# Two-layer GATv2 kernel: the left and right linear products in two passes, and layer 2's batch norm and PReLU applied after PE's transposes

### Which function is being tuned?

```python
def gatv2(x, src, dst, eattr, Wl, Wr, We, att, b, n):
    xl = x @ Wl
    xr = x @ Wr
    xj = xl[src]
    h = leaky_relu(xj + xr[dst] + eattr @ We, 0.2)
    logits = h @ att
    m = segment_max(logits, dst, n)
    ex = exp(logits - m[dst])
    alpha = ex / segment_sum(ex, dst, n)[dst]
    return segment_sum(xj * alpha[:, None], dst, n) + b

x0 = x
h = layernorm(x)
h = gatv2(h, ..., Wl1, Wr1, We1, att1, b1)
h = prelu(bn_train(h, g1, beta1), a1)      # the norm and PReLU that the diff moves
h = gatv2(h, ..., Wl2, Wr2, We2, att2, b2)
h = prelu(layernorm(x) + bn_train(h, g2, beta2), a2)
x = x0 + h
x = x + moe(layernorm(x))
```

### What does the change do?

The right products move to a pass of their own, after the 50 left ones. The transposed input must live until then: it stays in `H`, whose rows are no longer needed once they are transposed. In layer 2 PE transposes the centred `H` directly, without POOL's copy; ACT applies scale, shift and Relu twice, once as they are and once with both signs turned, per half of a block, and DVE adds the negative part times minus the slope. The per-feature scale and shift come from four more transposes at the start of the stage. DVE copies `XL` out in layer 2 and clears `H` in both layers, a chunk after the last `XR` copy of its ten blocks. SP loads layer 2's parameter rows behind the table's stores.

```diff
@@ tiles
-        hT = Es
+        hT = H[:, :, 0:2 * PB]
+        hT_neg = Es[:, :, :, :].rearrange("p s g n -> p s (g n)")
@@ sp, behind the stores of the table
-                if l:
-                    sp.wait_ge(s_feat, NB // 2)
-                for i, v in enumerate((b_d, g_d, beta_d)):
...
+                if l:
+                    sp.wait_ge(s_bn_col, 1)
+                for i, v in enumerate((b_d, g_d, beta_d)):
@@ pool
-                for c in range(CH):
-                    if l:
-                        with pool.Fori(0, CB // 2) as turn:
...
-                    g.memset(chunk(Hn, c), 0.0).then_inc(s_cleared, 1)
@@ act
+                if l:
+                    act.wait_ge(s_bn_col, 1)
+                    for k in range(NB):
+                        s = k % 2
+                        act.wait_ge(s_tp, NB + k + 1)
+                        if k >= 2:
+                            act.wait_ge(s_hT, NB + k - 1)
+                        for c in range(2):
+                            half = slice(c * PB, (c + 1) * PB)
+                            a.activation(hT[:, k, half], ps[:, 4 + s, half], ACT.Relu, bias=bn_col[:, 2 + c:3 + c], scale=bn_col[:, c:c + 1])
+                            ins = a.activation(hT_neg[:, s, half], ps[:, 4 + s, half], ACT.Relu, bias=bn_neg[:, 2 + c:3 + c], scale=bn_neg[:, c:c + 1])
+                        ins.then_inc(s_bn_h, 1)
@@ pe
+                if l:
+                    pe.wait_ge(s_bn, 1)
+                    for i, row in enumerate((scale_row, rows[:, 2, :])):
+                        for c in range(2):
+                            mm = t.transpose(ps[:, 6, (2 * i + c) * P:(2 * i + c + 1) * P], row[:, c * P:(c + 1) * P], ident[:, :])
+                    mm.then_inc(s_bn_T, 1)
                 pe.wait_ge(s_wext, l + 1)
-                for k, j in periods(pe, NB, 2, 1):
+                for k in range(NB + 1):
                     if live(k, 0, NB):
                         if reused(k, 0, 2) or l:
                             pe.wait_ge(s_hT, l * NB + k - 1)
-                        pe.wait_ge(s_staged, l * NB + k + 1)
-                        transposed(j, s_tp)
+                        if l == 0:
+                            pe.wait_ge(s_staged, k + 1)
+                        for c in range(2):
+                            rows_in = H[0:PB, k, c * P:(c + 1) * P] if l else staged[0:PB, k % 2, c * P:(c + 1) * P]
+                            mm = t.transpose(ps[:, 4 + k % 2, c * PB:(c + 1) * PB], rows_in, ident[0:PB, 0:PB])
+                        mm.then_inc(s_tp, 1)
                     if live(k, 1, NB):
-                        s = (j - 1) % 2
+                        s = (k - 1) % 2
                         pe.wait_ge(s_hT, l * NB + k)
                         if reused(k, 1, 2) or l:
                             pe.wait_ge(s_xl, l * NB + k - 2)
-                            pe.wait_ge(s_xr, l * NB + k - 2)
-                        for h in range(2):
-                            for c in range(2):
-                                mm = t.matmul(ps[0:PB, 2 * s + h, 0:W], hT[:, s, c, :], Wlr[:, c, h * W:(h + 1) * W], start=c == 0, stop=c == 1)
+                        for c in range(2):
+                            mm = t.matmul(ps[0:PB, s, 0:W], hT[:, k - 1, c * PB:(c + 1) * PB], Wlr[:, c, 0:W], start=c == 0, stop=c == 1)
                         mm.then_inc(s_lin, 1)
...
+                for k in range(NB):
+                    s = k % 2
+                    if k >= 2:
+                        pe.wait_ge(s_xr, l * NB + k - 1)
+                    for c in range(2):
+                        mm = t.matmul(ps[0:PB, 2 + s, 0:W], hT[:, k, c * PB:(c + 1) * PB], Wlr[:, c, W:2 * W], start=c == 0, stop=c == 1)
+                    mm.then_inc(s_lin_r, 1)
@@ dve
-                    for t, j in periods(dve, NB // 2, 5, 2):
...
+                    for k in range(NB + 1):
+                        if k < NB:
+                            s = k % 2
+                            dve.wait_ge(s_bn_h, k + 1)
+                            v.scalar_tensor_tensor(hT[:, k, :], hT_neg[:, s, :], neg_slope[:, :], hT[:, k, :], ALU.mult, ALU.add).then_inc(s_hT, 1)
+                        if k:
+                            dve.wait_ge(s_lin, NB + k)
+                            v.tensor_copy(XL[0:PB, k - 1, 0:W], ps[0:PB, (k - 1) % 2, 0:W]).then_inc(s_xl, 1)
...
+                for k in range(NB):
+                    xr_out(l, k)
+                    if k % CB == CB - 1:
+                        v.memset(chunk(Hn, k // CB), 0.0).then_inc(s_cleared, 1)
@@ dve, end of layer 1
+                if l == 0:
+                    v.tensor_scalar(neg_slope[:, :], slope[:, :], -1.0, None, ALU.mult).then_inc(s_bn, 1)
+                    dve.wait_ge(s_bn_T, 1)
+                    v.tensor_copy(bn_col[:, :], ps[:, 6, 0:4 * P:P])
+                    v.tensor_scalar(bn_neg[:, :], ps[:, 6, 0:4 * P:P], -1.0, None, ALU.mult).then_inc(s_bn_col, 1)
```

More of the change, by code:

```diff
@@ L17 @@
 from contextlib import ExitStack
-from itertools import chain
 import concourse.bass as bass
@@ L163, in program @@
         staged = mk
-        hT = Es
+        hT = H[:, :, 0:2 * PB]
+        hT_neg = Es[:, :, :, :].rearrange("p s g n -> p s (g n)")
+        bn_col = sb("bn_col", [P, 4])
+        bn_neg = sb("bn_neg", [P, 4])
+        neg_slope = sb("neg_slope", [P, 1])
         Srow = sb("Srow", [P, 2, G, P])
@@ L311, in program @@
         s_we = sem("s_we")
-        s_feat = sem("s_feat")
-        s_in_link = sem("s_in_link")
+        s_bn = sem("s_bn")
+        s_bn_T = sem("s_bn_T")
+        s_bn_col = sem("s_bn_col")
+        s_bn_h = sem("s_bn_h")
         s_rows = sem("s_rows")
@@ L323, in program @@
         s_staged = sem("s_staged")
+        s_lin_r = sem("s_lin_r")
         s_tp, s_hT, s_lin, s_xr, s_xl = (sem(n) for n in ("s_tp", "s_hT", "s_lin", "s_xr", "s_xl"))
@@ L389, in program, with blocks_by_chunk @@
         SORT_LINKS = 2 + SC
-        def blocks_by_chunk(engine, l):
-            if l:
-                yield from periods(engine, NB, 2, 1)
-                return
+        def blocks_by_chunk(engine):
             for c in range(CH):
@@ L460, in _ @@
                     sp.dma_start(XR[PB + j:PB + j + 1, :, :], WeB[0:1, j:j + 1, :].to_broadcast([1, NB, W])).then_inc(s_we, 16)
-                if l:
-                    sp.wait_ge(s_feat, NB // 2)
-                for i, v in enumerate((b_d, g_d, beta_d)):
-                    sp.dma_start(rows[:, i, :], v.partition_broadcast(P)).then_inc(s_rows, 16)
-                sp.dma_start(slope[:, :], a_d.partition_broadcast(P)).then_inc(s_rows, 16)
                 if l == 0:
@@ L474, in _ @@
                         sp.dma_start(xl_v[a:b_, c * CB:(c + 1) * CB], XL[a:b_, c * CB:(c + 1) * CB]).then_inc(s_table, 16)
+                if l:
+                    sp.wait_ge(s_bn_col, 1)
+                for i, v in enumerate((b_d, g_d, beta_d)):
+                    sp.dma_start(rows[:, i, :], v.partition_broadcast(P)).then_inc(s_rows, 16)
+                sp.dma_start(slope[:, :], a_d.partition_broadcast(P)).then_inc(s_rows, 16)
                 sp.wait_ge(s_edges_out, 16 * 6)
@@ L593, in _ @@
                                          edge_slot[0:PB, :], None).then_inc(s_sort_put, 16)
[L596 to L602, removed]
             pool.wait_ge(s_src_out, 32)
@@ L673, in _ @@
                     act.wait_ge(s_stairs, 1)
-                for k, j in blocks_by_chunk(act, l):
-                    if l == 0 and j == 0 and isinstance(k, int) and 0 < k < NB:
+                for k, j in blocks_by_chunk(act) if l == 0 else ():
+                    if j == 0 and isinstance(k, int) and 0 < k < NB:
                         root(ln_rstd, k // CB, k // CB + 1)
@@ L679, in _ @@
                         s = j % 2
[L680 to L683, removed]
+                        act.wait_ge(s_tp, k + 1)
+                        act.sem_inc(s_tick)
+                        a.activation(hT[:, bass.ds(k, 1), :], ps[:, 4 + s:5 + s, 0:2 * PB], ACT.Copy).then_inc(s_hT, 1)
                     if live(k, 1, NB):
                         s = (j - 1) % 2
-                        act.wait_ge(s_lin, l * NB + k)
+                        act.wait_ge(s_lin, k)
                         act.sem_inc(s_tick)
-                        a.activation(XL[0:PB, bass.ds(k - 1, 1), :], ps[0:PB, 2 * s:2 * s + 1, 0:W], ACT.Copy).then_inc(s_xl, 1)
+                        a.activation(XL[0:PB, bass.ds(k - 1, 1), :], ps[0:PB, s:s + 1, 0:W], ACT.Copy).then_inc(s_xl, 1)
+                if l:
[10 more added lines that the diff above has]
+                        ins.then_inc(s_bn_h, 1)
                 act.wait_ge(s_stairs, 1)
@@ L833, in node_sum @@
                 return t.matmul(ps[:, 0, 0:D], ones[0:PB, :], srcv[0:PB, bass.ds(b_, 1), 0:D], **flags)
-            def transposed(j, done):
-                for c in range(2):
-                    mm = t.transpose(ps[:, 4 + j % 2, c * PB:(c + 1) * PB],
```

(23 more changed lines are left out.)

### Where does the old version spend its time?

One profiled execution on the slowest core, in us unless ns is written; L12 is line 12 of the kernel. 1 busy time (PEld: TensorE's weight loads), 2 busy tenths in 40 slices (PEclk: granted clock), 3 DMA queues, 4 the chain that ended last, 5 costly groups with the idle time before them and its releaser, 6 DMA issues.

```text
span 3816.3 us, 93462 instructions
## 1 busy us (share of the span) xinstructions
PE 3277.7 (86%) x16822; PEld 2535.6 (66%) x16823; DVE 2947.4 (77%) x9953; ACT 2614.8 (69%) x9033; POOL 1938.9 (51%) x1958
## 2 busy tenths in 40 slices
PE   3899999999999998796999999999999724599994
PEld 2688888888888886574666666666666424366662
DVE  4489999999999998785999999999999888211112
ACT  1399999999999997535999999999998513111210
POOL 1176666666666663035767677677775024311110
PEclk9999999999999999898999999999999955699997
DMA  5255555555555553007666666666665272221215
GB/s 134 71 140 133 134 133 133 132 134 134 134 134 133 133 133 78 11 0 167 151 144 148 145 145 149 145 146 147 146 146 121 54 166 79 57 89 53 81 55 145
DMA packets 306982, 449.91 MB, mean 118 GB/s; under 512 B 53204, under 2 KB 244869, under 8 KB 306922
## 3 DMA queue, kind: packets, MB, share of 16 engines
q0 software_dynamic: 94336, 246.64, 25.5%
q1 hardware_dynamic: 212586, 202.64, 22.5%
HBM read 399.01 MB, written 49.76 MB: 118 GB/s over the span
## 4 chain that ended last, share of the span: by engine, by line
PE 18%; ACT 12%; issue 11%; DVE 6%; ACTq 2%; DVEq 1%; SPq 1%; DMA 1%; POOL 1%; POOLq 0%
PE ps L1009 6%; PE ps L999 6%; ACT ETs L722 4%; PE ps L879 3%; ACT Es L710 2%; PE ps L913 2%; ACT resc L724 1%; ACT old_min L735 1%; ACT mpos L746 1%; ACT zs L704 1%; ACTq L698 1%; DVE zs L1280 1%; PE ps L889 1%; POOL tok_buf L644 1%; DVE H L1464 1%
## 5 line engine op out<-in xcount | busy, mean ns | idle before, releaser
L630 POOL DMA_INDIRECT xj<-xl_table,src_step x1760 | 1717.5, 976 | 808.0 <-PE ps L879 439.2
L879 PE MATMUL ps<-xj,Es 128*125 128x256 f32 x3520 | 944.2, 390 | 83.7 <-ACT Es L710 77.9
L913 PE MATMUL ps<-XR,ST 128*128 x3520 | 928.5, 387 | 80.3 <-issue 45.9
L1280 DVE CUSTOM_DVE_ANT_0 zs<-zs,att_relu 128x256 f32<-128x256 f32 x1760 | 846.1, 481 | 4.5 <-ACT zs L704 2.0
L879 PEld LDWEIGHTS ps<-xj,Es 128*125 128x125 f32 x3520 | 596.9, 187 | 284.0 <-ACT Es L710 112.8
L913 PEld LDWEIGHTS ps<-XR,ST 128*128 128x128 f32 x3520 | 603.3, 191 | 152.8 <-issue 105.5
L1303 DVE TENSOR_TENSOR zs<-xj,ps 128x514 f32<-128x514 f32 x880 | 603.1, 685 | 15.2 <-DMA xj<-xl_table,src_step 7.5
L704 ACT ACTIVATE zs<-zs 128x512 f32<-128x512 f32 x880 | 545.4, 620 | 90.7 <-issue 77.6
L1255 DVE SCALAR_TENSOR_TENSOR H<-H,resc,ps 125x256 f32 x880 | 421.1, 479 | 115.6 <-issue 67.7
L722 ACT ACTIVATE ETs<-mk,new_min 125x256 f32<-125x256 f32 x880 | 447.1, 508 | 41.6 <-DVE new_min L1271 33.9
L1271 DVE CUSTOM_DVE_ANT_0 mk<-mpos,ps,old_min 125x256 f32<-125x256 f32 x880 | 420.5, 478 | 48.3 <-ACT mpos L746 11.6
(11 more groups left out here) (241 smaller groups left out, 4351.5 us busy)
## 6 DMA issues: line engine op xcount, KB each, us to landing
dst_b<-dst_rows SPq DMA_DIRECT2D x880, 128.0 KB
xj<-xl_table,src_step POOLq DMA_INDIRECT x1760
XR<-in_L_ffn_w SPq DMA_DIRECT2D x16, 1024.0 KB, 7.7
ST<-ea_rows SPq DMA_DIRECT2D x880, 2.0 KB
xl_table<-XL SPq DMA_DIRECT2D x10, 1124.4 KB
tok_buf<-mpos SPq DMA_DIRECT2D x1, 7838.5 KB
XR<-tok_buf SPq DMA_DIRECT2D x8, 899.5 KB
y_tok<-mpos SPq DMA_DIRECT2D x1, 6144.0 KB
```

The source lines that it names most:

```text
L630: g.indirect_dma_start(xj[:, s, u, :], None, xl_table[l], bass.IndirectOffsetOnAxis(src_step[:, u, k:k + 1], 0)).then_inc(s_xj[s], 16)
L879: mm = t.matmul(ps[0:PB, 6, 0:D], Es[:, s, u, :], xj[:, r, u, 0:D], start=u == 0, stop=u == G - 1)
L913: mm = t.matmul(ps[:, 2 * s + u, 0:W], ST[:, r, u * P:(u + 1) * P], XR[:, bass.ds(blocks[j], 1), :].rearrange("p o w -> p (o w)"), start=T ...
L1280: return v.tensor_tensor_reduce(zs[:, s, u, 0:D], zs[:, s, u, 0:D], att_relu[:, :], 1.0, zs[:, s, u, D:W], ALU.mult, ALU.add, nlog[:, r, u ...
```

### What were the times without the change?

| | |
|---|---|
| profiled execution | 3818.44 us, span 3816.3 us |
| busy over the span | PE 86%, DVE 77%, ACT 69%, POOL 51% |
| layer 1, linear stage | first ACT copy 67.22 us, last PE product ends 174.85 us |
| layer 2, scale row (DVE L1380) ends | 1616.34 us |
| layer 2, first PE transpose | 1620.41 us |
| one block of the layer norm's input (DVE L1204) and its statistics (L1131) | 0.42 us each |
| POOL clear of ten blocks of `H` (L622) | 2.23 us, five in each layer |
| granted PE clock | 1.00 from 1640 to 1730 us, 0.69 to 1740, 0.50 to 1750, 0.62 to 1760 |

### What was predicted before the run?

The linear stages were taken as bound by PE; layer 2 was to gain 3 to 4 us plus about 2 from the clock, layer 1 some 2, about 7 us less in sum: 3812.5 us, range 3800 to 3826.

### Did it help?

Run time stayed within half a per cent, up by 0.20%.

The changed kernel takes 3826.64 us (median of 20 runs, 3821.33 to 3830.41) beside 3818.91 us for the kernel before (20 runs, 3814.84 to 3821.29). The ratio is 1.0020, 95% interval 1.0013 to 1.0027: slower by about 8 us, where about 7 us less had been forecast. Its profiled execution has a span of 3827.2 us, 10.9 us more than before.

The account below looks back on a forecast made before the run.

Parts of the forecast that it names:

- the gap: Layer 2, behind the last product: 29 us to the first gathered rows, to go as stores run under two passes.
- three terms of the sum: Forecast times of the right passes with clears, of the left passes, and about 2 us gained from PE's clock.
- The clears: Right pass, clears of H now on DVE: about 3 us added to 50 products of 0.91 us in layer 2.
- the left passes: Layer 2: about 1.6 us per block, ending near 1702; layer 1: 1.05 us a block with four pauses, ending near 134.
- the clock: Ahead of layer 2's loop: PE's clock no longer falls to 0.50 in the gap, about 2 us gained.
- The chain: Layer 2's left pass: every second block chained through product, transpose, ACT, DVE's add and four handovers, 3.25 us.
- the handovers: Layer 2's left pass: four handovers between engines in the chain, about 0.4 us in all.
- ACT's term: Layer 2's left pass: four biased activations of 125 columns per block, perhaps 0.33 us each overlapped, 1.35 us in the chain.
- strongest way to a slower kernel: Layer 2's first pass: ACT's operations don't overlap, handovers longer, 2.0 us a block, about 3832 us; slower had chance 0.15.

### Why was the prediction wrong?

**The main cause.** The change closes the gap that it aims at, and gives back more than that in two places. The ten clears of the state were moved from GpSimd to DVE, between the copies on which PE's right pass waits: with these clears alone put back on GpSimd the kernel went from 1.0020 of the time before to 0.9973, 17 to 18 us less. And batch norm and PReLU by ACT, as built with two buffers, made layer 2's left pass a chain in which each engine waits for the one before it: with a third buffer and PE's transposes one block further ahead it took 0.9985, with the input back on DVE alone 0.9987, about 12 us either way. With the clears on GpSimd and the input on DVE together it took 0.9932, 26 us less than the kernel before. So splitting the products into two passes does not bring the loss. Nor is it shown to bring much: 17 of the 26 us came in the kernel before from SP's order alone, its parameter loads moved behind the table's stores (0.9950), and the intervals of the two runs, 0.9933 to 0.9967 and 0.9916 to 0.9949, overlap.

**The gap was read rightly, its cause only in part.** The prediction said that the 29 us between layer 2's last product (1728.6 us) and the first use of gathered rows (1757.7 us) would go, since the stores would run under the passes. They did: in the changed kernel that first use waits 2.00 us for PE and for no transfer. But it gave the credit to the two passes. With only SP's parameter loads moved behind the stores, the kernel before took 0.9950 (17 us less), and the gap shrank to 15.4 us. About half of the gap was the order of one queue. That order is part of the diff, and the prediction did not price it apart.

**The step that failed: three terms of the sum.** The clears were put at 3 us in each right pass and cost 8, the left passes were put too low by 7 us in all, and 2 us were counted for the clock that gave at most a half. Forecast and trace, by parts of the stages (layer 1 from its first left product, layer 2 from the variance row on DVE; the forecast's own times, less these starts in the kernel before):

| part | forecast, us | changed kernel, us |
|---|---|---|
| layer 1, left pass | 66.4 | 68.4 |
| layer 1, right pass to the end of the last clear | 51.0 | 54.8 |
| layer 1, from there to the first use of gathered rows | 2.5 | 3.7 |
| layer 2, start and left pass | 88.9 | 93.5 |
| layer 2, right pass to its last product | 48.0 | 51.6 |
| layer 2, from there to the first use | 4.0 | 6.8 |

Both stages together were forecast 5 us shorter than before and came out 13 us longer. Of these 18 us some 11 are the right passes, the clears and the restart of the loop, in both layers, and 7 are the left passes.

**The clears.** The prediction gave each right pass "about 3 us for the clears" and read that size from no row. Ten blocks took 10.68 instead of 8.7 us, so the four clears inside a pass cost 8 us; the forecast of 0.91 us a block, where 0.87 was measured, gave 2 of them back. PE's products come each 0.87 us, while a clear holds DVE for 2.19 us and for 0.48 ahead of it. The two PSUM buffers cover less than that, so PE stands still for 1.74 us at each clear. The fifth clear and the restart behind it cost more than reckoned too: from the end of the last copy to the first use it took 6.3 us, and 5.1 with the clears on GpSimd.

**The left pass.** For layer 2 the prediction took product 0.91, transpose 0.14, ACT 1.35, DVE 0.45 and handovers (from one engine's end to the next one's start) 0.4, 3.25 us for two blocks. The chain is the right mechanism; it took 3.45 us. What remains beside product, transpose, ACT and DVE's 0.48 us is 0.43 us, so the handovers were hardly longer than supposed. The forecast was too low in ACT's term: ACT starts an operation each 0.34 us, but in a chain the last one counts in full, so that the four take 1.49 us from 1646.07 to 1647.56. The prediction named as its strongest way to a slower kernel that ACT's operations don't overlap and the handovers are longer, at 2.0 us a block; neither happened, and a block took 1.73 us. That is 6 us more than forecast over the pass, less about 2 us by which the stage started sooner. It also did not ask whether another form of the input would be cheaper: with batch norm and PReLU on DVE the left pass ran at 1.29 us a block. In layer 1 the prediction's own figures (50 times 1.05 and four pauses of 2.3 us behind a first product at 67.65 us) add up to 129 us and not to the 134 that it used; the pass took 2 us more than even that.

The Trainium skill, page "ScalarE: Activation LUTs", section "What ACT_TABLE_LOAD costs", states 186 ns plus 0.833 ns a column for an ACTIVATE, about 93 ns more for each pointer operand, and an overlap of about 93 ns back to back. For 125 columns with scale and bias as pointers that is an estimate of 0.48 us long and 0.38 us apart; the trace has 0.45 to 0.46 and 0.34, close to it.

**The clock gave next to nothing.** The prediction counted about 2 us because PE's clock would no longer fall in the gap ahead of layer 2's loop. PE idled 4.65 us there, and the granted clock fell all the same, as the windows of the changed kernel show (PE, PEld, DVE, ACT and POOL busy, then the granted clock, DMA share, GB/s):

```profile
1760.00:1765.00 5.00, 1.13 (x6) 0.66 (x4) 3.17 (x6) 0.00 (x0) 0.00 (x0) 0.93 0.00 0
1765.00:1770.00 5.00, 3.79 (x8) 2.52 (x8) 2.03 (x7) 1.35 (x3) 0.00 (x0) 0.50 0.12 17
1770.00:1775.00 5.00, 4.25 (x12) 2.96 (x13) 3.30 (x12) 3.86 (x10) 0.00 (x0) 0.50 0.18 50
1775.00:1780.00 5.00, 5.00 (x20) 3.97 (x18) 3.86 (x14) 3.99 (x15) 0.91 (x1) 0.71 0.13 40
```

The first stretch of 5 us at 1.00 begins 12 us behind the first use of gathered rows in both kernels (at 1780 us, and at 1770 us before), and the loop's first eight steps take 23.7 us beside 24.2. In layer 1 the clock did come back sooner, from 195 us instead of 200, with the first use 2 us later; there the first eight steps take 24.5 us beside 24.9. So the term is worth half a microsecond a layer at most.

**What adds up, and what stays open.** The profiled spans differ by 10.9 us: 12.9 more in the stages, 0.9 less in the two loops, 3.5 less ahead of layer 1's first product, and 2.4 more behind the two loops. The changed kernel's profiled execution is 2.3 us above its median and the earlier kernel's 0.5 below, hence the 7.7 us between the medians. Open is why the edge loops differ between the variants, of which there is one trace each: layer 1's took 1304 to 1305 us, but 1298 in both kernels with the clears on GpSimd, and layer 2's took 1189 to 1192 us, but 1195 with those clears, 1199 with the input on DVE and 1202 with both. So what a stage saves and what the kernel saves agree only within about 10 us. With the third buffer the loops do not explain it: its profiled span is 18.6 us below the changed kernel's, and so are its stages. The medians differ by 15.4 us, since the changed kernel's profiled execution was one of its slower ones; they are from two chips, and by the ratios to the kernel before the difference is 12 to 13 us. Nor was it tried to have the third buffer and GpSimd's clears together.

### What carries over to other kernels?

When an engine with spare time takes over a job, look at how long one piece of it holds the engine against what the buffers behind it cover: a clear of 2.2 us between copies that PE awaits each 0.87 us cost 2.0 us each time, although DVE was half idle. Before restructuring a stage to hide a transfer, look at what the issuing queue waits for; here moving four loads behind the stores gave 17 us by itself. And count a producer chain per ring: with two buffers the sum of all steps and handovers, divided by two, must be below the pace of the slowest engine, or a third buffer is worth more than a faster operation. In that sum the last of several overlapping operations stands with its full length.

### What did the runs show of the hardware?

Ahead of layer 2's loop PE idled for 4.65 us, waiting for the first one-hot tile, and the granted clock went from 1.00 to 0.50. It stayed there for ten microseconds in which PE was 76% to 85% busy. Ahead of layer 1's loop PE idled for 4.76 us, and there the clock was 0.73 and 0.59 in two stretches of 5 us and then 1.00. From these means it was at its lower level for an estimated 7 us there, and for 14 us around the start of layer 2's loop, after nearly the same pause. In the right passes PE stood still for 1.74 us at each clear, and the clock stayed at 1.00 (1740 to 1760 us).

With three buffers the recorded length of ACT's operations grew in the course of the pass, from 0.46 to 1.17 us with a median of 0.99; with two buffers it was 0.45 to 0.46 us in the middle of the pass. They started 0.34 us apart in both, wherever ACT did not wait. Here are two of the former:

```profile
1650.91 0.95 ACT L686 ACTIVATE H<-ps,bn_col 128x125 f32<-128x125 f32 x1
1651.26 0.95 ACT L687 ACTIVATE mk<-ps,bn_neg 128x125 f32<-128x125 f32 x1
```

The length of one is not its cost when they queue; the distance between starts is.

DVE's clear has the opposite fault: its row says 2.19 us, all ten times, and each time 0.48 us stand ahead of it in which DVE waits for nothing. From the end of the copy before to the start of the copy behind, a clear takes DVE 2.6 us.

GpSimd's clears of 2.23 to 2.26 us ran beside DVE's copies out of PSUM without lengthening them (0.43 us with and without). The Trainium skill, page "SBUF — State Buffer", section "SBUF: two separate sides", says that only certain DVE operations, those in a two-port mode or with two SBUF inputs, block against GpSimd; by that rule such copies are free of it, and the trace agrees.
